# CIN tower on one core: the gram product as three passes over split operands

**Profiler page.** How to read it: one execution, slowest core, us unless ns; L and a number is a source line. 1 busy time by engine, 2 the same in 40 slices (tenths; PEclk the granted TensorE clock), 3 DMA queues, 4 the chain that set the end, 5 groups by cost and what they waited for, 6 DMA issues and landing times.

```text
span 1369.0 us, 21766 instructions
## 1 busy us (share of the span) xinstructions
PE 1312.0 (96%) x5941; PEld 1012.6 (74%) x5941; DVE 1026.3 (75%) x3271; ACT 754.8 (55%) x2590; POOL 1078.2 (79%) x1088
## 2 busy tenths in 40 slices
PE   2499999999999999999999999999999999999998
PEld 2367677877778777787777777787777877777777
DVE  2178788768887688777887688866887768876883
ACT  2156565456655566555654566645665556654672
POOL 7678888887888878888788887888788887754573
PEclk9699999999999999999999999999999999999999
DMA  9431321113111131212212131111312112111000
GB/s 267 86 112 46 60 64 44 55 38 79 52 52 46 26 84 46 67 45 40 71 32 72 48 66 57 53 41 37 79 53 67 38 30 80 36 64 50 1 1 1
DMA packets 119818, 78.26 MB, mean 57 GB/s; under 512 B 83192, under 2 KB 88832, under 8 KB 119440
## 3 DMA queue, kind: packets, MB, share of 16 engines
q1 hardware_dynamic: 109712, 74.30, 19.7%
q0 software_dynamic: 9984, 2.58, 2.1%
HBM read 72.97 MB, written 3.87 MB: 56 GB/s over the span
## 4 chain that ended last, share of the span: by engine, by line
PE 86%; POOL 7%; DVE 3%; issue 2%; ACT 1%; DMA 1%; SPq 0%; POOLq 0%; DVEq 0%; ACTq 0%
PE y L449 19%; PE y L451 19%; PE y L450 19%; PE l L425 13%; PE tl L474 5%; PE gr L460 5%; POOL e_land L337 5%; DVE acc L800 2%; PE gr L416 1%; POOL psum L354 1%; PE tl L495 1%; PE tl L487 1%; PE tl L484 1%; POOL total L363 1%; POOL psum L358 1%
## 5 line engine op out<-in xcount | busy, mean ns | idle before, releaser
L800 DVE SCALAR_TENSOR_TENSOR acc<-y,e_sc,acc 128x128 f32<-128x128 f32 x2688 | 739.1, 343 | 183.4 <-PE y L451 181.3
L657 ACT ACTIVATE prods<-y,e_sc 128x128 f32<-128x128 f32 x2048 | 584.7, 372 | 529.0 <-PE y L451 397.5
L449 PE MATMUL y<-w1hi,x1hi 128*128 128x512 f32 (+1 forms) x1280 | 595.0, 465 | 6.2 <-DVE acc L800 4.1
L451 PE MATMUL y<-w1hi,x1lo 128*128 128x512 f32 (+1 forms) x1280 | 494.8, 387 | 0.0
L450 PE MATMUL y<-w1lo,x1hi 128*128 128x512 f32 (+1 forms) x1280 | 494.6, 386 | 0.0
L354 POOL TENSOR_TENSOR psum<-psum,prods 128x512 f32<-128x512 f32 x256 | 348.8, 1363 | 125.3 <-ACT prods L657 100.9
L337 POOL DMA_INDIRECT e_land<-in_tbl,ids_sb x312 | 306.3, 982 | 88.7 <-issue 63.7
L449 PEld LDWEIGHTS y<-w1hi,x1hi 128*128 128x128 f32 x1280 | 241.0, 188 | 94.6 <-issue 22.0
L450 PEld LDWEIGHTS y<-w1lo,x1hi 128*128 128x128 f32 x1280 | 241.4, 189 | 76.2 <-issue 35.8
L451 PEld LDWEIGHTS y<-w1hi,x1lo 128*128 128x128 f32 x1280 | 240.2, 188 | 48.8
L425 PE MATMUL l<-pairs,w0t 117*128 117x512 f32 x448 | 230.3, 597 | 0.3 <-DVE pairs L764 0.3
(11 more groups left out here) (80 smaller groups left out, 521.3 us busy)
## 6 DMA issues: line engine op xcount, KB each, us to landing
x0s<-x_scratch SPq DMA_DIRECT2D x224, 234.0 KB
x0a<-x_scratch SPq DMA_DIRECT2D x32, 234.0 KB
e_land<-in_tbl,ids_sb POOLq DMA_INDIRECT x312, 2.4
gram<-in_L_rec_W SPq DMA_DIRECT2D x2, 2496.0 KB, 12.4
x_scratch<-e_land SPq DMA_DIRECT2D x32, 104.0 KB, 3.9
w2T<-in_L_rec_W SPq DMA_DIRECT2D x2, 760.5 KB, 7.8
wt<-in_W_top SPq DMA_DIRECT2D x1, 768.0 KB
w2T<-in_L_rec_W SPq DMA_DIRECT2D x2, 370.5 KB, 7.7
```

What stands on the lines that cost most here:

```text
L449: pe.matmul(bank[:, 0:w], lhsT=hi, rhs=w1hi[:, cols], start=True, stop=False)
L451: pe.matmul(bank[:, 0:w], lhsT=lo, rhs=w1hi[:, cols], start=False, stop=True).then_inc(ready, 1)
L657: ins = act.activation(prods[:, e, j * H:(j + 1) * H], bank[:, j * H:(j + 1) * H], ACT.Copy, scale=e_sc[:, q % 2, d, k * JB + j:k * JB + j ...
L800: ins = dve.scalar_tensor_tensor(a, yj, x, a, ALU.mult, ALU.add)
```

**Old kernel.**

| what | value |
|---|---|
| time, median of 3 runs | 1369.62 us (1369.18 to 1371.06) |
| the profiled execution: its own time | 1370.72 us |
| the profiled execution: its span | 1369.0 us |
| TensorE matmuls busy | 1312.0 us, 96% of the span |
| VectorE busy | 1026.3 us, 75% |
| ScalarE busy | 754.8 us, 55% |
| GpSimd busy | 1078.2 us, 79% |
| TensorE on the chain that ended last | 86% of the span |
| granted TensorE clock, mean | 0.989 of full speed |

**Computes.**

```python
def _cin_layer(X0, Xi, W, b):                  # H = 128 outputs
    Wr = W.reshape(H, F0_, Fi)
    return jnp.einsum('hjk,bjd,bkd->bhd', Wr, X0, Xi) + b[None, :, None]
X0 = embedded_features                          # (1024, 39, 16)
for W, b in Ws:                                 # three layers
    Xi = _cin_layer(X0, Xi, W, b)
    res.append(Xi.sum(axis=2))                  # summed over d
z = jnp.concatenate(res, axis=1)
h = jnp.concatenate([z, dense_ctx], axis=1)
h = jnp.maximum(h @ W_top1 + b_top1, 0.0)       # 400 -> 512
h = jnp.maximum(h @ W_top2 + b_top2, 0.0)       # 512 -> 256
y = h @ W_top3                                  # 256 -> 1
```

**Change tried.**

`x2t` and the blocks of X0 are each split into an upper part, rounded by a ScalarE copy to the single-pass type, and a lower part, the rest, which VectorE subtracts (for the blocks, once a chunk on the unmasked X0 before ScalarE masks both parts). The gram is upper by upper, upper by lower and lower by upper, three matmuls into one bank. ScalarE masks 16 blocks a chunk in place of 8, in four portions in place of two, rounds `e_sc` once a chunk and `x2t` once a tile; VectorE makes one rest a chunk and one a tile. ScalarE's `round_x2(n-2)` stands at step 3 of tile n, VectorE's `rest_of_x2(n-2)` at step 4, and TensorE's gram(n-2) stays at step 6.

```diff
@@ -49,8 +49,9 @@
 S_X1, S_XL = 32, 34
 S_ESC = 3
 
-S_GRAM = 6
-DIAG_AT = {11: 0, 15: 1}
+S_X2_HI, S_X2_LO, S_GRAM = 3, 4, 6
+S_E_HI, S_E_LO = 3, 5
+DIAG_AT = {8: 0, 11: 1, 15: 2, 18: 3}
 
 DENSE_AT = (1, 2)
 W2_AT = {(2 + 3 * n // NB, 3 * n % NB): n for n in range(13)}
@@ -121,7 +122,12 @@
         psum2 = sb("psum2", [P, 2 * H])
         total = sb("total", [P, 2 * H])
         x2t = sb("x2t", [P, X2_SLOTS, H])
-        diag = sb("diag", [P, 2, TPC, TB, JX])
+        x2hi = sb("x2hi", [P, 2, H], F32R)
+        x2lo = sb("x2lo", [P, 2, H], F32R)
+        e_hi = sb("e_hi", [P, TPC, F], F32R)
+        e_lo = sb("e_lo", [P, TPC, F])
+        diag_hi = sb("diag_hi", [P, 2, TPC, TB, JX], F32R)
+        diag_lo = sb("diag_lo", [P, 2, TPC, TB, JX], F32R)
         gram = [sb(f"gram{n}", [P, JX, P]) for n in range(2)]
         w1raw = gram[0][:, :, :].rearrange("p j b -> p (j b)")
         w2raw = gram[1][:, :, :].rearrange("p j b -> p (j b)")
...
@@ -363,8 +373,8 @@
                 pool.tensor_tensor(total[:, :], psum2[:, :], acc[:, n % 2, :, :].rearrange("p m h -> p (m h)"),
                                    ALU.add).then_inc(folded, 1)
                 wait(pool, folded, 2 * n + 2)
-                if n >= X2_SLOTS:
-                    pool.wait_ge(gr_ready, gram_use(n - X2_SLOTS) + 1)
+
+                wait(pool, x2_lo, n - X2_SLOTS + 1)
                 pool.tensor_tensor(x2t[:, n % X2_SLOTS, :], total[:, 0:H], total[:, H:2 * H], ALU.add).then_inc(x2_ready, 1)
 
             for n in range(TILES):
@@ -452,14 +462,17 @@
 
             def gram_tile(n):
                 q, d = divmod(n, TPC)
-                pe.wait_ge(x2_ready, n + 1)
+                pe.wait_ge(x2_hi, n + 1)
+                pe.wait_ge(x2_lo, n + 1)
                 pe.wait_ge(diag_made, q + 1)
                 if n < 2 * TPC:
                     pe.wait_ge(setup_done, 1)
                 pe.wait_ge(gr_read, gram_use(n))
-                pe.matmul(gr[:, 0:TB * JX], lhsT=x2t[:, n % X2_SLOTS, :],
-                          rhs=diag[:, q % 2, d, :, :].rearrange("p b j -> p (b j)"),
-                          start=True, stop=True).then_inc(gr_ready, 1)
+                hi = diag_hi[:, q % 2, d, :, :].rearrange("p b j -> p (b j)")
+                lo = diag_lo[:, q % 2, d, :, :].rearrange("p b j -> p (b j)")
+                pe.matmul(gr[:, 0:TB * JX], lhsT=x2hi[:, n % 2, :], rhs=hi, start=True, stop=False)
+                pe.matmul(gr[:, 0:TB * JX], lhsT=x2hi[:, n % 2, :], rhs=lo, start=False, stop=False)
+                pe.matmul(gr[:, 0:TB * JX], lhsT=x2lo[:, n % 2, :], rhs=hi, start=False, stop=True).then_inc(gr_ready, 1)
 
             def dense_transpose(k):
                 pe.wait_ge(dense_loaded, (k + 1) * 16)
@@ -627,15 +640,30 @@
 
                 act.wait_ge(gr_read, esc_use(q) + 1)
 
+            def round_e(q):
+                note_e_sc(q)
+
+                wait(act, e_rest, q)
+                wait(act, diag_made, q)
+                act.activation(e_hi[:, :, :], e_sc[:, q % 2, :, :], ACT.Copy).then_inc(e_rounded, 1)
+
             def diag_blocks(q, part):
                 if part == 0:
-                    note_e_sc(q)
+                    act.wait_ge(e_rounded, q + 1)
+                    act.wait_ge(e_rest, q + 1)
                     if q >= 2:
                         act.wait_ge(gr_ready, gram_use(TPC * (q - 1) - 1) + 1)
-                for b in range(part * TB // 2, (part + 1) * TB // 2):
-                    ins = act.activation(diag[:, q % 2, :, b, 0:F], e_sc[:, q % 2, :, :], ACT.Copy, scale=mask[:, b:b + 1])
-                if part == 1:
+                for b in range(part * TB // 4, (part + 1) * TB // 4):
+                    act.activation(diag_hi[:, q % 2, :, b, 0:F], e_hi[:, :, :].bitcast(F32), ACT.Copy, scale=mask[:, b:b + 1])
+                    ins = act.activation(diag_lo[:, q % 2, :, b, 0:F], e_lo[:, :, :], ACT.Copy, scale=mask[:, b:b + 1])
+                if part == 3:
                     ins.then_inc(diag_made, 1)
+
+            def round_x2(n):
+                act.wait_ge(x2_ready, n + 1)
+                if n >= 2:
+                    act.wait_ge(gr_ready, gram_use(n - 2) + 1)
+                act.activation(x2hi[:, n % 2, :], x2t[:, n % X2_SLOTS, :], ACT.Copy).then_inc(x2_hi, 1)
 
             def round_x1(q):
                 act.wait_ge(l0_mm, (q + 1) * T0)
@@ -700,12 +728,18 @@
                     at = d * NB + s
                     if at == S_ESC + 1 and q + 1 < CHUNKS:
                         copy_e_sc(q + 1)
+                    if at == S_E_HI:
+                        round_e(q)
                     if at in DIAG_AT:
                         diag_blocks(q, DIAG_AT[at])
                     if at == S_X1 and q + 1 < CHUNKS:
                         round_x1(q + 1)
+                    if s == S_X2_HI and n >= 2:
+                        round_x2(n - 2)
                     if s == S_GRAM + 1 and n >= 2:
                         read_gram(n - 2)
+                    if n == TILES - 1 and s == NB - 1:
+                        round_x2(n - 1)
                     if i >= 1:
                         tail_steps(i - 1, u, s)
                     if i == LAST and (u, s - 1) == LAST_DENSE_AT:
@@ -714,6 +748,7 @@
                     if s in act_steps(n):
                         layer1_bank(n, s)
             read_gram(TILES - 2)
+            round_x2(TILES - 1)
             read_gram(TILES - 1)
             act.wait_ge(tl_ready, tl_use(LAST, 2))
             act.activation(z2T[:, :], tl[:, 0:P], ACT.Identity, bias=b2sum[:, :]).then_inc(last_z2, 1)
@@ -749,8 +784,9 @@
                                   w1hi[:, cols].bitcast(F32), ALU.subtract).then_inc(w_lo, 1)
             dve.wait_ge(consts_done, 5)
             for n in range(2):
-                ins = dve.tensor_copy(diag[:, n, :, :, F],
-                                      mask[:, :].rearrange("p (o b) -> p o b", o=1).to_broadcast([P, TPC, TB]))
+                ones = mask[:, :].rearrange("p (o b) -> p o b", o=1).to_broadcast([P, TPC, TB])
+                dve.tensor_copy(diag_hi[:, n, :, :, F], ones)
+                ins = dve.tensor_scalar(diag_lo[:, n, :, :, F], ones, 0.0, None, ALU.mult)
             ins.then_inc(setup_done, 1)
             dve.wait_ge(bias_mm, 1)
             dve.tensor_tensor(bt1x[:, :], tl[:, 0:TOP1 // P], bt1[:, :], ALU.add).then_inc(bias_done, 1)
@@ -763,6 +799,19 @@
                 wait(dve, l0_mm, m - P_SLOTS + 1)
                 dve.tensor_tensor(pairs[:, m % P_SLOTS, :], x0a[:, q % 2, :], x0s[0:PR, t, :], ALU.mult)\
                     .then_inc(pairs_made, 1)
+
+            def rest_of_e(q):
+                dve.wait_ge(e_rounded, q + 1)
+
+                wait(dve, diag_made, q)
+                dve.tensor_tensor(e_lo[:, :, :], e_sc[:, q % 2, :, :], e_hi[:, :, :].bitcast(F32), ALU.subtract).then_inc(e_rest, 1)
+
+            def rest_of_x2(n):
+                dve.wait_ge(x2_hi, n + 1)
+                if n >= 2:
+                    dve.wait_ge(gr_ready, gram_use(n - 2) + 1)
+                dve.tensor_tensor(x2lo[:, n % 2, :], x2t[:, n % X2_SLOTS, :], x2hi[:, n % 2, :].bitcast(F32), ALU.subtract)\
+                    .then_inc(x2_lo, 1)
 
             def split_x1(q):
                 i, c = divmod(q, CH)
@@ -813,6 +862,12 @@
                         pair_products(q + 1, t)
                     if at == S_XL and q + 1 < CHUNKS:
                         split_x1(q + 1)
+                    if at == S_E_LO:
+                        rest_of_e(q)
+                    if s == S_X2_LO and n >= 2:
+                        rest_of_x2(n - 2)
+                    if n == TILES - 1 and s == NB - 1:
+                        rest_of_x2(n - 1)
                     if s in dve_steps(n):
                         layer1_bank(n, s)
             dve.wait_ge(folded, 2 * TILES - 1)
@@ -820,9 +875,10 @@
             dve.tensor_tensor(last_total[:, :], psum2[:, :], acc[:, (TILES - 1) % 2, :, :].rearrange("p m h -> p (m h)"),
                               ALU.add).then_inc(last_summed, 1)
             dve.wait_ge(last_summed, 1)
-            dve.wait_ge(gr_ready, gram_use(TILES - 1 - X2_SLOTS) + 1)
+            dve.wait_ge(x2_lo, TILES - X2_SLOTS)
             dve.tensor_tensor(x2t[:, (TILES - 1) % X2_SLOTS, :], last_total[:, 0:H], last_total[:, H:2 * H], ALU.add)\
                 .then_inc(x2_ready, 1)
+            rest_of_x2(TILES - 1)
             for m in range(2, TOP1 // P):
                 dve.wait_ge(last_top1, m + 1)
                 dve.tensor_scalar(h1T[:, m, :], last_bank(m)[:, 0:P], bt1x[:, m:m + 1], 0.0, ALU.add, ALU.max)\
```

More of the change, by code:

```diff
@@ L179, in cin_tower @@
         gr_read = sem("gr_read")
+        e_rounded = sem("e_rounded")
+        e_rest = sem("e_rest")
         diag_made = sem("diag_made")
+        x2_hi = sem("x2_hi")
+        x2_lo = sem("x2_lo")
         yd_ready = sem("yd_ready")
```

**After the run.** Change in run time: +5.6%.

The changed kernel takes 1446.16 us (1445.31 to 1446.74), the kernel before 1369.49 us in the same comparison: a ratio of 1.0558, 95% interval 1.0542 to 1.0574. It is slower by some 77 us, and the forecast was 1364 us, within 1353 to 1379.

The account below looks back on a forecast made before the run. The prediction took TensorE, 96% busy, to bound the kernel: 1369.6 us, less 12 for cheaper grams, plus 6 for waits and 1 at the end, gave 1364.6 us; it predicted 1364 us, range 1353 to 1379.

Parts of the forecast that it names:

- TensorE bounds the kernel and a gram's cost counts in full: Where the change acts, TensorE is 96% busy; gram cost counts in full, ScalarE and VectorE work only where TensorE waits.
- The saving per gram: On TensorE, three single passes at 0.45 us replace a gram of about 0.53 us; 10 to 14 us over 128 tiles.
- ScalarE can hold its added work: ScalarE, 55% busy, can hold 8 more masks at 434 ns plus roundings, 4 to 5 us a chunk of about 40.
- once TensorE has waited, its readers lag less: At the gram of step 6, a wait reduces the readers' lag, so few waits for x2's rest follow.
- one or two waits per 16 tiles, 6 us: TensorE's waits at the gram for x2's parts, counted as 8 times about 0.8 us.
- The strongest way to the other side: Gram waits in most chunks, 32 times 0.7 us, 22 us against 12 gained: 1380 us; slower by over 0.2% given 0.33.
- The forecast's 1 us for the end: At the program's end the last gram waits for both steps, ScalarE's rounding and VectorE's rest: under 1 us more.
- VectorE's added work: VectorE, making the rests, gains about 1.5 us a chunk, counting only where TensorE comes to wait for it.

**Why the prediction was wrong.**

**The main cause.** Three short passes save TensorE about 0.10 us a tile, 13 us in all, but the lower part of x2 that they need, VectorE's rest, comes too late: TensorE waits for it ahead of 67 of 128 grams, 69 us of idle time, with about 16 us of restarts (0.24 us a wait beyond the listed idle time) and 11 us at half clock behind them. Less the 13 us saved and the 6 us of waits that the kernel before had at its banks and its gram, that is 77 us, against a span 74.6 us longer and a time 77 us longer. With a constant tile in place of the lower part alone, so that TensorE no longer waited for VectorE's rest while all the work was still done, the kernel took 1381.5 us in place of 1446.2, 65 us less; with a constant tile for both parts it took 1378.5 us, 68 us less.

**That TensorE bounds the kernel and a gram's cost counts in full: half right.** The saving per gram was forecast at 0.08 to 0.11 us (its own figures, 0.53 less 0.45 us, give the 0.08; the 0.11 stands on no row) and measured at 0.10 us where the gram doesn't wait. But it does not reach the end even without the waits: with a constant tile in place of x2 in all three passes and VectorE's rest of x2 left out, the time was 1369.8 us, a ratio of 1.0003 (0.9993 to 1.0013) to before. TensorE then stands 10.5 us, in place of 4.1, before banks that VectorE has not read, and ahead of all nine of these waits VectorE had waited 1.5 to 3.1 us for GpSimd's sum.

**That ScalarE can hold its added work: right for the main loss.** The masks took 0.44 to 0.45 us each, forecast at 0.43, and ScalarE is 60% busy; at all 67 waits the gram started 0.10 us after the end of VectorE's rest, and at 66 of them the rest had not waited for ScalarE. With the wait for the rest taken away (1381.5 us), ScalarE's rounding did hold TensorE up, by 14.8 us in 18 tiles.

**The step that failed: "once TensorE has waited, its readers lag less", one or two waits per 16 tiles, 6 us.** The forecast named the right place, VectorE's rest behind the bank of step 3 and, in the last of a chunk's four tiles, behind the split of x1 for the next chunk, and took the wait for a lag, which one wait would pay off. The readers did lag less: VectorE waited 53.9 us for GpSimd's sum in the kernel before and 2.8 us in the changed one, ScalarE 125.6 and 31.7 us for GpSimd to free its products. The waits came all the same, 67 of them and 69 us. VectorE can begin a bank only when TensorE has written it, and the rest stands behind that bank, so a TensorE that waits in one tile also starts the next tile's bank later, and with it the next rest: a path runs from TensorE's step 2 through VectorE's banks of steps 2 and 3, split (1.26 us) and rest (0.28 us) back to TensorE's step 6, anew in each last tile of a chunk (that of the last chunk has no split). In one such tile it took 3.50 us against 1.92 us of TensorE's own steps 3 to 5, and the wait of 1.58 us is the difference. All 32 last tiles waited, 1.29 us each on average, and in all of them VectorE's last pause (over 0.1 us) ahead of the rest was itself a wait for TensorE. That holds for 60 of the 67 waits, though in most first and second tiles the pause lies 7 to 8 us back. In six second tiles of a chunk it was a wait for GpSimd's sum (0.47 to 0.48 us); those six gram waits, 9.0 us, do go with a late GpSimd.

Moved by order alone, the time followed: with the rest put ahead of the split of x1 the kernel took 1411.1 us, with the rest ahead of the bank of step 3 as well 1388.7 us, and with the gram one step later instead 1410.4 us.

**The strongest way to the other side was the one that came**, and was priced too low: waits in most chunks, 32 of 0.7 us, 22 us. The last tiles alone waited 41.3 us, the first and second tiles 24.2 us more, and neither the restart (0.24 us a wait) nor the clock had a term. The forecast's 1 us for the end came as 1.9 us, ahead of the last gram but one.

**Two shares without a term: the rest as load, and the rest beside GpSimd.** Leaving VectorE's rest out of the kernel with a constant tile for both parts brought 1378.5 to 1369.8 us, 8.7 us. VectorE's added work was forecast at 1.5 us a chunk, right for a rest of 0.28 us; it came to 1.9 us, as 34 of the 128 rests took over 0.5 us, all beside work of GpSimd. As far as TensorE waited for it, that lengthening makes up 16.5 of the 69 us of waits, read from the trace and not taken out by an experiment of its own.

**What to carry to other kernels.**

Before a piece of work is moved to another engine, follow the path: what that engine does ahead of it in its own order, back to the last thing that the consumer itself must release. If this takes longer than the consumer's own work between these two points, the consumer waits in every round, however idle the engines are; the busy shares before (ScalarE 55% and VectorE 75% here) say nothing of it. And a saving on the bounding engine is worth something only as far as the next engine leaves room: here grams cheaper by 13 us brought nothing even with their waits for x2 and VectorE's rest taken away.

**What the runs showed of the hardware.**

In the changed kernel the 128x128 subtraction that makes VectorE's rest took 0.28 us or up to 1.35 us, by what GpSimd was doing. VectorE:

```profile
749.22 1.35 DVE L813 TENSOR_TENSOR x2lo<-x2t,x2hi 128x128 fp32r<-128x128 f32 x1
```

and GpSimd beside it, in two additions:

```profile
747.46 2.96 POOL L364 TENSOR_TENSOR psum<-psum,prods 128x512 f32<-128x512 f32 x2
```

The subtraction, begun at 749.22, ended at 750.57, 0.15 us after GpSimd's additions at 750.42. Of the 34 that took over 0.5 us, 24 end 0.15 to 0.16 us after an addition of GpSimd that had begun before them, and the other ten 0.28 to 0.30 us after the end of one of its gathers. Twelve that had begun 0.02 to 0.28 us ahead of an addition kept 0.28 to 0.30 us. The Trainium skill, in SBUF — State Buffer, section "Who interferes with whom", states that a VectorE instruction with two SBUF inputs contends with a GpSimd instruction that reads SBUF; the ends of the 24 agree.

In the changed kernel TensorE's granted clock fell to 0.50 of full speed behind seven idle times of 2.06 to 2.22 us (behind one of 2.22 us eight matmuls of 512 columns started 0.43 us apart in place of 0.23), and did not behind two others of 2.22 us. The Trainium skill, in TensorE: Matmul & The Clock Gate, section "Part 1: The HAM clock gate", has two states of this clock, 1.2 and 2.4 GHz; the granted 0.50 and 1.00 agree. Shorter idle times did not rule it out: the clock also fell behind 1.60 us with a constant tile in place of the lower part of x2 (with another idle time of 0.52 us shortly before) and behind 1.79 us with one in place of both parts, but not behind six of 1.54 us in the kernel with the gram one step later.
